# Block transposes on VectorE in place of TensorE transposes in a conditioned mixture-of-experts kernel

**Profile.** One profiled execution on the slowest core, in us unless ns is written; L12 is line 12 of the kernel. 1 busy time (PEld: TensorE's weight loads), 2 busy tenths in 40 slices (PEclk: granted clock), 3 DMA queues, 4 the chain that ended last, 5 costly groups with the idle time before them and its releaser, 6 DMA issues.

```text
span 1395.1 us, 25324 instructions
## 1 busy us (share of the span) xinstructions
PE 1378.1 (99%) x10184; PEld 1112.0 (80%) x10184; DVE 855.2 (61%) x1418; ACT 452.9 (32%) x665; POOL 71.2 (5%) x134
## 2 busy tenths in 40 slices
PE   6999999999999999999999999999999999999999
PEld 5787787877877877878778888888888888888887
DVE  4782743635616527346269877766777666777664
ACT  4544334333343253343444422222222222222211
POOL 1200201002002011020000000000000000000000
PEclk9999999999999999999999999999999999999999
DMA  8215424143352063341448766566666656666551
GB/s 264 93 53 177 141 89 155 48 155 112 113 175 84 34 204 111 109 136 53 165 135 283 279 237 229 213 206 232 218 231 225 215 207 229 221 230 227 212 206 61
DMA packets 157683, 236.02 MB, mean 169 GB/s; under 512 B 9982, under 2 KB 120446, under 8 KB 156030
## 3 DMA queue, kind: packets, MB, share of 16 engines
q1 hardware_dynamic: 153118, 231.31, 48.0%
q0 software_dynamic: 3840, 1.97, 0.5%
q10 hardware_dynamic: 608, 1.11, 0.3%
HBM read 156.76 MB, written 77.59 MB: 168 GB/s over the span
## 4 chain that ended last, share of the span: by engine, by line
PE 96%; ACT 1%; issue 1%; DVE 1%; SPq 1%; DMA 0%; DVEq 0%
PE bank_a L1196 25%; PE chain_a L1235 25%; PE bank_bc L1196 19%; PE chain_c L1235 12%; PE chain_b L1235 6%; PE bank_bc L1129 4%; PE bank_bc L1147 4%; ACT b L588 1%; DMA w_f<-in_L_ffn_A 0%; DVE b L841 0%; ACT w L619 0%; PE bank_bc L1155 0%; PE bank_bc L1105 0%; ACT w_f L563 0%; DVE s L841 0%
## 5 line engine op out<-in xcount | busy, mean ns | idle before, releaser
L1235 PE MATMUL chain_a<-w,op 128*128 128x512 f32 x1536 | 364.1, 389 | 0.0
L1196 PE MATMUL bank_a<-slot,w 128*128 128x512 f32 x1536 | 362.7, 392 | 0.5 <-ACT w_f L563 0.4
L1235 PEld LDWEIGHTS chain_a<-w,op 128*128 128x128 f32 x1536 | 288.2, 188 | 59.8
L1196 PEld LDWEIGHTS bank_a<-slot,w 128*128 128x128 f32 x1536 | 285.3, 188 | 61.8 <-issue 1.4
L1196 PE MATMUL bank_bc<-slot,w 128*128 128x512 f32 x1152 | 268.4, 391 | 0.0
L1196 PEld LDWEIGHTS bank_bc<-slot,w 128*128 128x128 f32 x1152 | 215.1, 188 | 50.7 <-issue 6.5
L1235 PE MATMUL chain_c<-w,op 128*128 128x512 f32 x768 | 184.5, 389 | 0.0
L1235 PEld LDWEIGHTS chain_c<-w,op 128*128 128x128 f32 x768 | 144.1, 188 | 29.9
L948 DVE TENSOR_TENSOR io<-chain_a,io 128x512 f32<-128x512 f32 x128 | 88.3, 690 | 121.5 <-PE chain_a L1235 121.4
L668 ACT ACTIVATE op<-p 128x512 fp32r<-128x512 f32 x96 | 57.1, 626 | 294.4 <-DVE p L910 231.7
L774 DVE TENSOR_TENSOR slot<-b,slot 128x1024 fp32r<-128x1024 f32 x32 | 39.9, 1247 | 183.8 <-ACT slot L595 183.8
(11 more groups left out here) (69 smaller groups left out, 904.9 us busy)
## 6 DMA issues: line engine op xcount, KB each, us to landing
x_in<-in_x SPq DMA_DIRECT2D x64, 512.0 KB, 4.7
p<-h_dram SPq DMA_DIRECT2D x32, 1024.0 KB, 7.7
gt<-g_dram SPq DMA_DIRECT2D x256, 128.0 KB
io<-in_x SPq DMA_DIRECT2D x32, 1024.0 KB, 5.3
out<-io SPq DMA_DIRECT2D x31, 1024.0 KB, 3.9
h_dram<-out_t SPq DMA_DIRECT2D x96, 256.0 KB, 2.1
h_dram<-out_u SPq DMA_DIRECT2D x8, 1024.0 KB, 5.0
b_stage<-in_L_ffn_B SPq DMA_DIRECT2D x8, 512.0 KB, 4.3
```

What stands on the lines that cost most here:

```text
L1196: last = nc.tensor.matmul(up_bank(j, m), w7[j][:, a, c, m * P:(m + 1) * P], o[:, b, c % 2, :], start=(first and c == 0 and i == 0), stop=( ...
L1235: last = nc.tensor.matmul(chain_of(q, j), o[:, a, kt, :], w[:, b, kt, :], start=(first and kt == 0 and i == 0), stop=(kt == HK - 1 and i = ...
```

**Timings so far.**

- time, median of 3: 1396.17 us (1395.94 to 1396.44)
- the profiled execution: 1396.85 us, its span 1395.1 us
- TensorE matmul busy: 1378.1 us, 99%
- VectorE busy: 855.2 us, 61%
- ScalarE busy: 452.9 us, 32%
- GpSimd busy: 71.2 us, 5%
- share of TensorE in the chain that ended last: 96%
- conditioning, matmuls of L1129: 73.2 us in 4096 matmuls
- router, matmuls of L1147: 61.2 us in 512 matmuls

**Reference program.**

```python
W = weights[condition]                          # 128 items, 16 conditions, 64x64 each
xf = einsum('bct,bcd->bdt', x, W)               # x: 128 x 64 x 1024, float32
xf = xf.reshape(8192, 1024)
scores = xf @ Wr.T                              # 64 experts
top_vals, top_idx = top_k(scores, 16)
G = zeros(8192, 64).at[rows, top_idx].set(softmax(top_vals))
h = einsum('nd,krd->nkr', xf, A)                # rank 16 per expert
out = x + 2.0 * einsum('nkr,kdr->nd', h * G[:, :, None], B)
```

**Change tried.** VectorE turns B, the scores and the gates in blocks of 32 by 32; where blocks have to change place as well, DMAs do that (`load_rows`, `store_b`, `store_gates`). TensorE's `turn_b`, `scores_by_rows` and `turn_gates`, ScalarE's `b_evict` and `gates_out`, and GpSimd's `order_b` are gone. B's next block is turned during the fourth product of a round, and stored from `b_turned` before the fifth product's results are; the factor 2 goes from B to the gates. The second conditioning of a round (k = 1) writes banks 2 and 3 in place of 0 and 1, and waits for the additions of the sixth product there.

```diff
+    Q = 32
+    QS = P // Q
-                b_order = sb(s_ctx, "b_order", [P, DC, KPM, R])
+                b_turned = sb(s_ctx, "b_turned", [P, QS, Q, DC])
...
+        def y_bank(k):
+            return 2 if k == 1 else 0
+        def turned_quarter(a, i):
+            return a[i * Q:(i + 1) * Q]
...
             def store_b(n):
-                sp.wait_ge(bt_out, 2 * n + 2)
-                sp.dma_start(bt_dram[n % 2, n // 2, :, :], b_out[:, :]).then_inc(bt_stored, 16)
+                sp.wait_ge(bt_out, n + 1)
+                for i in range(QS):
+                    sp.dma_start(bt_dram[n % 2, n // 2, :, i * 2 * P:(i + 1) * 2 * P]
+                                 .rearrange("(b l) d -> l b d", l=Q),
+                                 turned_quarter(b_turned, i).rearrange("l b p j -> l b (p j)")
+                                 ).then_inc(bt_stored, 16)
+            def load_rows(q):
+                sp.wait_ge(s_turned, q + 1)
+                for gi in range(2):
+                    for e in range(2):
+                        for half in range(2):
+                            sp.dma_start(turned_quarter(rows2, 2 * gi + half)[:, e, :, :],
+                                         turned_quarter(turned, 2 * gi + e)[:, half, :, :]
+                                         ).then_inc(rows_in, 16)
...
             def store_gates(q):
-                sp.wait_ge(gt_out, q + 1)
-                for half in range(2):
-                    sp.dma_start(g_dram[:, 2 * q:2 * q + 2, half, :],
-                                 sg0[half * K:(half + 1) * K, :].rearrange("k (g t) -> k g t", g=2)
-                                 ).then_inc(gt_stored, 16)
+                sp.wait_ge(g_turned, q + 1)
+                for gi in range(2):
+                    for half in range(2):
+                        sp.dma_start(g_dram[:, :, 2 * q + gi, half, :].rearrange("e l t -> l e t"),
+                                     turned_quarter(sg0, 2 * gi + half).rearrange("l (e t) -> l e t", e=2)
+                                     ).then_inc(gt_stored, 16)
...
+                load_rows(q)
                 for m in range(HK):
                     store_h(q, 1, m)
...
+                if more:
+                    store_b(q + 1)
                 for m in range(HK):
                     store_h(q, 4, m)
...
                 if more:
-                    store_b(q + 1)
                     load_x(q + 1, 4)
                     load_x(q + 1, 5)
...
-            def rows_of(r):
-                dve.wait_ge(st_ps, r + 1)
-                dve.wait_ge(bt_stored, 16 * (r + 1))
-                nc.vector.tensor_copy(rows2[:, :, :, :], bank_bc[:, 3, :].rearrange("p (t g k) -> p g t k", g=2, k=K)
-                                      ).then_inc(rows_out, 1)
+            def turn_scores(r):
+                dve.wait_ge(s_out, r + 1)
+                nc.vector.transpose(turned[:, :, :, :].rearrange("p h b l -> p (h b l)"), sg0[:, :]
+                                    ).then_inc(s_turned, 1)
+            def turn_gates(q):
+                dve.wait_ge(topk, 2 * STEPS * (q + 1))
+                dve.wait_ge(s_turned, q + 1)
+                nc.vector.transpose(sg0[:, :].rearrange("p (e b l) -> p b e l", e=2, l=Q),
+                                    gates_n[:, :, :].rearrange("p b (e l) -> p b e l", e=2)).then_inc(g_turned, 1)
+            def turn_b(n):
+                dve.wait_ge(b_landed, 16 * (n + 1))
+                nc.vector.transpose(b_turned[:, :, :, :].rearrange("p b l j -> p j b l"),
+                                    b_stage[:, :, :].rearrange("p k (j r) -> p j k r", r=R)).then_inc(bt_out, 1)
...
                     if half == 0:
-                        dve.wait_ge(bt_ps, 2 * (q + 1))
+                        dve.wait_ge(bt_stored, 16 * QS * (q + 1))
...
             a_combine(NT4)
+            turn_b(0)
...
                         up_lo(p + 1, 0)
-                        rows_of(q)
+                        turn_scores(q)
                         up_lo(p + 1, 1)
...
+                    if more and j == 3:
+                        turn_b(q + 1)
                     if j in (3, 4):
                         for step in range(CHOSEN, STEPS + 1):
                             gating(2 * q + j - 3, step)
+                    if j == 4:
+                        turn_gates(q)
...
                 if k == 0 and r > 0:
                     pe.wait_ge(t_add, 12 * (r - 1) + 8 + 2)
-                elif n > 0:
-                    pe.wait_ge(y_kept, n)
+                elif k == 1 and r > 0:
+                    pe.wait_ge(t_add, 12 * (r - 1) + 8 + 4)
+                elif k > 1:
+                    pe.wait_ge(y_kept, n if k > 2 else n - 1)
...
                     elif m == 2:
+                        pe.wait_ge(s_kept, q + 1)
+                    else:
                         pe.wait_ge(s_out, q + 1)
-                    else:
-                        pe.wait_ge(rows_out, q + 1)
...
                         if more and j == 5 and m == 3:
                             condition(q + 1, 0)
-                            turn_b(q + 1, 0)
-                            turn_gates(q)
                             condition(q + 1, 1)
                         if more and j == 6:
-                            if m == 0:
-                                turn_b(q + 1, 1)
-                            elif m == 1:
+                            if m == 1:
```

More of the change, by code:

```diff
@@ L53, in conditioned_moe_kernel @@
     w_dram = nc.dram_tensor("w_dram", [4, P, HK, BANK], F32, kind="Internal").ap()
-    g_dram = nc.dram_tensor("g_dram", [K, NG, 2, 2 * P], F32, kind="Internal").ap()
+    g_dram = nc.dram_tensor("g_dram", [2, Q, NG, 2, 2 * P], F32, kind="Internal").ap()
     with ExitStack() as ctx:
@@ L91, in conditioned_moe_kernel @@
             sg0 = sb(u_ctx, "sg0", [P, BANK])
-            with ExitStack() as o_ctx:
-                b_out = sb(o_ctx, "b_out", [P, D])
-            rows2 = sb(u_ctx, "rows2", [P, 2, TILES, K])
+            turned = sb(u_ctx, "turned", [P, 2, 2 * TILES, Q])
+            rows2 = sb(u_ctx, "rows2", [P, 2, 2 * TILES, Q])
             rest = sb(u_ctx, "rest", [P, TILES, K])
             below = sb(u_ctx, "below", [P, TILES, K])
-            gates_n = sb(u_ctx, "gates_n", [P, 2, TILES, K])
+            gates_n = sb(u_ctx, "gates_n", [P, 2 * TILES, K])
             ginv = sb(u_ctx, "ginv", [P, TILES])
@@ L147, in conditioned_moe_kernel @@
         s_out = sem("s_out")
-        st_ps = sem("st_ps")
-        rows_out = sem("rows_out")
+        s_turned = sem("s_turned")
+        rows_in = sem("rows_in")
         b_landed = sem("b_landed")
-        b_ordered = sem("b_ordered")
-        bt_ps = sem("bt_ps")
         bt_out = sem("bt_out")
@@ L171, in conditioned_moe_kernel @@
         exp_done = sem("exp_done")
-        gt_ps = sem("gt_ps")
-        gt_out = sem("gt_out")
+        g_turned = sem("g_turned")
         gt_stored = sem("gt_stored")
@@ L249, in batch_split, with conditioned @@
             return slot(PROD * r + pair // 2, pair % 2)
-        def conditioned(i):
-            return bank_bc[:, 0:2, i * TILES * C:(i + 1) * TILES * C].rearrange("p h (t q) -> p t h q", t=TILES)
+        def y_bank(k):
+            return 2 if k == 1 else 0
+        def conditioned(k, i):
+            return bank_bc[:, y_bank(k):y_bank(k) + 2, i * TILES * C:(i + 1) * TILES * C
+                           ].rearrange("p h (t q) -> p t h q", t=TILES)
+        def turned_quarter(a, i):
+            return a[i * Q:(i + 1) * Q]
         def by_item(a):
@@ L334, in load_b_tiles @@
                 sp.wait_ge(y_ps, STEPS8 * (q + 1))
-                sp.wait_ge(bt_stored, 16 * (2 * kt + 2))
+                sp.wait_ge(bt_stored, 16 * QS * (2 * kt + 2))
                 sp.dma_start(b32[:, :, :], bt_dram[:, kt, :, :].rearrange("w p d -> p w d")).then_inc(bk_landed, 16)
@@ L372, in load_down_weights @@
                     which, half = {B11: (0, 0), B21: (1, 0), B22: (1, 1)}[w]
-                    sp.wait_ge(bt_stored, 16 * 2 * HK)
+                    sp.wait_ge(bt_stored, 16 * QS * 2 * HK)
                     src = bt_dram[which, :, :, half * BANK:(half + 1) * BANK].rearrange("k p d -> p k d")
@@ L382, in spread_gates @@
                 g, half = q // 2, q % 2
-                sp.wait_ge(gt_stored, 32 * (q // 4 + 1))
+                sp.wait_ge(gt_stored, 16 * QS * (q // 4 + 1))
                 if q < 2:
@@ L389, in spread_gates @@
                 for m in range(MC):
-                    src = g_dram[m * KPM:(m + 1) * KPM, g, half, :]
+                    k = m * KPM
+                    src = g_dram[k // Q, k % Q:k % Q + KPM, g, half, :]
                     sp.dma_start(gt[q % 2][:, m, :], src.unsqueeze(1).broadcast_to([KPM, R, 2 * P])
@@ L531, in _ @@
                                     base=0, pattern=[[-1, P]], channel_multiplier=1).then_inc(consts, 1)
[L533 to L540, removed]
             pool.wait_ge(cond_in, 16)
```

(82 more changed lines are left out.)

**Predicted.** TensorE, busy 99% of the span, was taken to bound the kernel. Gains of 11.8, 3.5, 0.87, 1.06 and 0.44 us sum to 17.6 us; with 1.3 us given back, 1379.8 us was predicted, range 1377.8 to 1384.0.

**Effect.** New time over old: 0.990, so faster.

| | before | after |
|---|---|---|
| time, median | 1396.17 us (1395.94 to 1396.56), 5 runs | 1382.43 us (1380.51 to 1384.08), 5 runs |
| ratio, 95% interval | | 0.990 [0.9889, 0.9911] |
| profiled execution: time, span | 1396.85 us, 1395.1 us | 1381.88 us, 1380.2 us |
| TensorE matmul busy | 1378.1 us | 1360.9 us |
| VectorE busy | 855.2 us | 874.5 us |

A forecast was written before the change was run, and what follows sets the result against it.

The forecast's parts named there:

- The transposes were priced at 0.44 us for four: On TensorE's queue: removing the scores' transposes gives 0.44 us in each of eight rounds, 3.5 us; the last gates 0.44 us.
- The border was forecast to lose 1.24 us between its two conditionings: At each of seven borders between rounds: 1.24 us goes, plus 0.44 us for B's other half; 1.68 us each, 11.8 in all.
- The allowance of 1.3 us for the first round: First round: the store of B stands in the queue ahead of the last two loads of x; 1.3 us given back.
- The work added to VectorE was put at about 3 us a round: On VectorE: transposes cost what additions of their size do, some 3 us a round, and fit into its idle time.

**Why the forecast was right, and the part of it that was not.**

The main cause: TensorE set the end before (99% busy) and the change took the transposes and the waits beside them out of its queue. Per border between rounds the chain fell from 3.98 us (3.54 us for two conditionings and what stood between them, 0.44 us for the second half of B) to 2.11 us. Seven borders give 7 times 1.87 = 13.1 us, the scores in eight rounds 3.5 us, B's first block 0.87 us, the gates of the last round 0.44 us, the wait on the first scores 1.06 us: 19.0 us. New waits of TensorE on rows of x take 4.07 us back, which leaves 14.9 us, and the spans of the two traces differ by 14.9 us (the start-up waits of the first 25 us vary by some tenths, so that the match is better than it can claim). The medians differ by 13.7 us.

That the time, 1382.43 us, lay in the range of 1377.8 to 1384.0 us is in part luck: 1.3 us of gain at the borders were not forecast, and neither were the waits on rows of x at later borders, 2.9 us in the trace and 4.3 us by the run that removed them. The two have opposite signs, and the time came out 2.6 us above the forecast 1379.8 us.

Point by point:

- **The transposes were priced at 0.44 us for four, from the chain, not at their record of 0.27 us each.** Right: eight transposes added to TensorE's queue in each of eight rounds made the kernel 7.4 us slower, 7.0 us by that price.
- **The border was forecast to lose 1.24 us between its two conditionings, once the second uses other banks.** Right in kind, and the new banks were needed for it. With the second conditioning put back into the old banks, and the transposes left off TensorE, the border lasted 3.55 us, against 3.54 us with eight transposes in it: TensorE's recorded wait for ScalarE's copy grew from 0.28 to 1.30 us. That kernel took 1387.49 us, so that without the new banks the change brings 8.7 of the 13.7 us, none of it from between the two conditionings, and the banks bring 5.1 us more, net of the waits on rows of x that come with the shorter border. The size was a little low: two conditionings in one go take 2.11 us, not 1.14 + 1.16 us, 0.19 us at each border and 1.3 us in all that the forecast did not have.
- **The allowance of 1.3 us for the first round, where a load of x stands behind the store of B.** Right in place and near in size, though the 1.3 us had no working behind them: the trace has 1.14 us, at the end of a chain of VectorE's combinations, its transpose of B, the stores and the load. With one of the two loads moved ahead of the stores of B, in a kernel whose later loads were moved ahead of the store of `out_u` already, the time fell from 1378.12 to 1377.10 us; the wait was 1.60 us in the trace with it and none without.
- **What was missed: the load of x at the later borders.** The forecast looked at the queue's order in the first round alone. There was a slack of 8.5 us before between the issue of the load for the third conditioning (202.93 us) and its need (211.44 us); taking 1.87 us out of TensorE's queue left 6.6 us (199.40 to 206.00 us), and the load, issued right behind the 1 MB store of `out_u`, took 6.8 to 7.6 us at the four borders that wait. They wait 0.24 to 0.99 us, 2.93 us in all. With the loads issued ahead of that store they landed in 4.6 us in place of 7.6 at the border of about 291 us (4.5 to 5.6 us at all seven), these waits went, and the time was 1378.12 us, 4.3 us less, with a spread of 1.0 us in place of 3.6. These waits so seem to make the time of the changed kernel vary from run to run: the three kernels without them spread by 0.5 to 1.5 us, the two with them by 2.8 and 3.6 us. The Trainium skill, DMA: Bandwidth & Descriptors, section "Queues, rings and completion order", says that each DMA engine takes a ring's descriptors in their order. The traces agree, as store and load swapped landing times (5.2 and 7.6 us, then 7.8 and 4.6 us) when they swapped places.
- **The work added to VectorE was put at about 3 us a round, at the price of additions.** The step was low for B: 2.13 us where an addition of 128 by 1024 takes 1.22 us; scores and gates were as forecast, 0.71 us each. Outside the first round it cost nothing: VectorE still waits for ScalarE ahead of its operand subtractions (35.7 us in all, 47.4 us before), and no row of TensorE's waits names VectorE. In the first round 2.02 us of B's transpose stand in the chain that ends in the 1.14 us wait above. The Trainium skill, VectorE: DVE Perf Modes, section "The three transpose paths", says that VectorE transposes blocks of 32 by 32 independently, not a full 128 by 128. The changed kernel agrees: it needs eight small DMAs a round to place the blocks of scores. They landed in 1.8 to 2.9 us, and no wait of VectorE is on them.

Not settled: why B's transpose takes 2.13 us. It reads and writes with strides, which the other two do less of, but no run separates that. New banks for the second conditioning with the transposes left on TensorE were not tried. Nor is it settled why the two loads of x behind the store took 6.2 to 7.0 us before, by the median of the two at a border, and 7.0 to 7.7 us after at the four borders that wait; after the change the second load follows the first sooner at three of the four, and the stores of gates come sooner; this was not tried alone.

**What to carry to other kernels.**

Work that stands in a wait is worth nothing until the wait goes as well: ask what would release the next instruction if the work were not there, and remove both (here, transposes and the reuse of a bank). When the bounding engine's queue gets shorter, every load that was timed against it loses as much slack; take the distance from issue to need, less the saving, against the longest landing time, and put loads that are waited for ahead of large stores that are not, in a shared queue. Price a short matmul by its share of the chain, not by its record.

**What was not expected of the hardware.**

- Two conditionings of 64 matmuls each back to back take 2.11 us, with a gap between them 1.14 and 1.16 us.
- The 1 MB store and the two 512 KB loads in one queue, at one border: the loads land after 7.6 us (median) behind the store and after 4.6 us ahead of it, while the store goes from 5.2 to 7.8 us.
- A VectorE transpose of 128 by 512 takes 0.71 us, one of 128 by 1024 with strided reads and writes 2.13 us, three times as much for twice the elements.
